# Residual rows of the expert tiles: loads moved from SyncE's queue to ScalarE's queue

**Profile.** One profiled execution on the slowest core, in us unless ns is written; L12 is line 12 of the kernel. 1 busy time (PEld: TensorE's weight loads), 2 busy tenths in 40 slices (PEclk: granted clock), 3 DMA queues, 4 the chain that ended last, 5 costly groups with the idle time before them and its releaser, 6 DMA issues. The chain is left out here.

```text
span 648.0 us, 23355 instructions
## 1 busy us (share of the span) xinstructions
PE 534.9 (83%) x8307; PEld 441.4 (68%) x8307; DVE 527.5 (81%) x1599; ACT 449.0 (69%) x1397; POOL 433.1 (67%) x852
## 2 busy tenths in 40 slices
PE   3789878899999999999999999985139988989981
PEld 1567666677777767777777777663139988989981
DVE  5879959988988988989889889885718878877871
ACT  3778768778778788787787787863126766766760
POOL 3611938888687686876876877847726766666663
PEclk9789879999999999999999999997559999999996
DMA  7978801111111111111111111011035466554430
GB/s 219 277 262 290 269 23 26 45 44 48 49 35 48 58 27 53 53 32 49 44 44 53 27 53 54 17 36 52 26 86 124 115 124 114 130 114 110 98 66 0
DMA packets 94289, 54.98 MB, mean 85 GB/s; under 512 B 48074, under 2 KB 90477, under 8 KB 94178
## 3 DMA queue, kind: packets, MB, share of 16 engines
q1 hardware_dynamic: 75882, 27.50, 18.8%
q0 software_dynamic: 5984, 13.13, 6.3%
q10 hardware_dynamic: 12312, 12.87, 6.0%
HBM read 17.78 MB, written 27.55 MB: 70 GB/s over the span
## 5 line engine op out<-in xcount | busy, mean ns | idle before, releaser
L768 ACT ACTIVATE pr<-bS,nmax 128x128 f32<-128x128 f32 x512 | 138.6, 380 | 54.1 <-DVE nmax L929 53.9
L688 POOL DMA_INDIRECT out<-ysum,rows x91 | 101.8, 1119 | 62.0 <-DVE ysum L1122 44.5
L929 DVE TENSOR_REDUCE nmax<-bS 128x4 f32<-128x512 f32 x128 | 82.0, 684 | 1.8 <-PE bS L1198 1.7
L675 POOL DMA_INDIRECT slots<-pay,slot x64 | 64.3, 1005 | 19.0 <-issue 16.9
L1227 PE MATMUL bT<-ident,pr 128*128 128x128 f32 x512 | 69.7, 278 | 7.5 <-ACT pr L768 7.5
L1111 DVE TENSOR_TENSOR staged<-staged 128x512 f16<-128x512 f32 x91 | 63.9, 702 | 3.1
L1109 DVE CAST staged<-staged 128x512 f16<-128x512 f32 x91 | 39.9, 439 | 30.0 <-ACT staged L846 24.4
L1227 PEld LDWEIGHTS bT<-ident,pr 128*128 128x128 f32 x512 | 57.7, 144 | 9.6 <-ACT pr L768 9.6
L846 ACT ACTIVATE staged<-bQ,bcols 128x128 f32<-128x128 f32 x124 | 35.3, 368 | 37.2 <-PE bQ L353 37.2
L630 POOL TENSOR_SCALAR ve<-mv 128x4 f32<-128x4 f32 x15 | 3.5, 233 | 70.3 <-DVE mv L970 70.3
L353 PE MATMUL bV<-wa_hi,xT 128*128 128x128 f16 x256 | 38.8, 226 | 9.7 <-DVE hn L947 9.7
(11 more groups left out here) (272 smaller groups left out, 2032.4 us busy)
## 6 DMA issues: line engine op xcount, KB each, us to landing
slots<-blank ACTq DMA_DIRECT2D x5, 1496.0 KB, 6.2
rows<-slots SPq DMA_DIRECT2D x22, 264.0 KB
slots<-blank ACTq DMA_DIRECT2D x3, 1632.0 KB, 11.0
adj<-in_adj SPq DMA_DIRECT2D x32, 128.0 KB, 2.4
xs<-in_x SPq DMA_DIRECT2D x7, 512.0 KB, 6.9
staged<-slots SPq DMA_TRANSPOSE x91
out<-ysum,rows POOLq DMA_INDIRECT x91
staged<-in_L_ffn_W SPq DMA_DIRECT2D x1, 1024.0 KB
```

The lines of the kernel that those rows point to most:

```text
L675: nc.gpsimd.indirect_dma_start(slots[:, :], bass.IndirectOffsetOnAxis(slot[j % 2][:, b:b + 1], 0), pay[j % PAYS][:, b, :], None).then_inc( ...
L688: nc.gpsimd.indirect_dma_start(flat, bass.IndirectOffsetOnAxis(rows[i // SET % SETS][:, i % SET, D:D + 1].bitcast(U32), 0), ysum[k][:, :], ...
L768: last = nc.scalar.activation(pr[l][r][:, j, a, :], bS[j][:, a * T:(a + 1) * T], ACT.Exp, bias=nmax[l][r][:, j, a:a + 1])
L929: nc.vector.tensor_reduce(nmax[l][r][:, j, :], bS[j][:, :].rearrange("p (a k) -> p a k", k=T), axis=AX.X, op=ALU.max, negate=True).then_in ...
```

**Timings so far.**

| | before |
|---|---|
| median of 3 runs | 649.1 us (645.92 to 649.94) |
| profiled execution, its own time | 649.76 us |
| its span | 648.0 us |
| PE busy | 534.9 us (83%) |
| DVE busy | 527.5 us (81%) |
| ACT busy | 449.0 us (69%) |
| POOL busy | 433.1 us (67%) |
| start of the experts' first matmul | 480.87 us |
| residual loads issued by SP | 22, 264 KB each at most |

**Task.**

```python
x = x + gnn(layernorm(x), adj)          # two layers, 4 heads, output projection, relu
xf = layernorm(x)
gate_scores = xf @ Wg + bg
_, idx = top_k(gate_scores, 2)
mask = one_hot(idx, 8).sum(axis=-2)
h = gelu(einsum('td,edh->teh', xf, W1) + b1, approximate=False)   # D 128, hidden 256
y = einsum('teh,ehd->ted', h, W2) + b2
x = x + einsum('ted,te->td', y, mask)
```

**Patch.** The load of a set's residual rows is issued by ScalarE instead of SP. The first two sets are loaded before the loop over the tiles, and set m is loaded in the round of tile 4(m-1)+1, ahead of that tile's gelu, with the same waits on old scatters.

```diff
                     sp.dma_start_transpose(xrT[i % LOADS][:, :, :], slots[at, 0:D].bitcast(F16)).then_inc(xr_in[i % LOADS], 16)
-                    if i % SET == 0:
-                        m, end = i // SET, min(i + SET, TILES)
-                        for t in range(i - SETS * SET, i - (SETS - 1) * SET):
-                            if t >= 0:
-                                sp.wait_ge(out_done[t % SCATTERS], 16 * (t // SCATTERS + 1))
-                        sp.dma_start(rows[m % SETS][:, 0:end - i, :],
-                                     slots[i * SLOTS:end * SLOTS, D:2 * D + 4].rearrange("(a p) c -> p a c", p=SLOTS)
-                                     ).then_inc(rows_in[m % SETS], 16)
...
                 act.wait_ge(tab_set, 2)
                 held = {}
+
+                def load_rows(m):
+
+                    i, end = m * SET, min((m + 1) * SET, TILES)
+                    for t in range(i - SETS * SET, i - (SETS - 1) * SET):
+                        if t >= 0:
+                            act.wait_ge(out_done[t % SCATTERS], 16 * (t // SCATTERS + 1))
+                    act.dma_start(rows[m % SETS][:, 0:end - i, :],
+                                  slots[i * SLOTS:end * SLOTS, D:2 * D + 4].rearrange("(a p) c -> p a c", p=SLOTS)
+                                  ).then_inc(rows_in[m % SETS], 16)
+
+                load_rows(0)
+                load_rows(1)
                 for i in range(TILES):
+                    if i % SET == 1 and 2 <= i // SET + 1 < -(-TILES // SET):
+                        load_rows(i // SET + 1)
```

**Predicted.** TensorE was taken to bound the experts' part, waiting mostly for transposed rows. From 649.1 us, 5 us saved on those waits and 0.5 us added back gave 644.6 us, range 638.5 to 649.

**Outcome.** The edit cost 1.1% of the run time.

The changed kernel takes 655.62 us (median of 4 runs, 653.09 to 657.73) against 649.52 us (645.92 to 650.71) of the kernel before: a ratio of 1.0113, 95% interval 1.0076 to 1.015. It is slower by about 6 us, where 644.6 us had been forecast. The profiled execution took 655.12 us.

What follows compares the result with a forecast made beforehand.

Steps and rivals of the forecast that it cites:

- TensorE sets the pace of the experts' part: Experts' part: TensorE's matmul groups follow tile by tile, stopped mostly by late transposed rows; 7.3 us of waits, 500-640 us.
- Taking the loads out of SP's queue: SP's queue: without residual loads ahead of transposes, at most 7.3 us of TensorE's waits go; about 5 us expected.
- The discount of 30% for packets on another queue: Residual bytes still travel beside the transposes on another queue, so only about 70% of 7.3 us was expected: 5 us.
- ScalarE has room for the issues: ScalarE: 22 issues of some 0.47 us, about 10 us, mostly fit in its 13.9 us of waits for TensorE.
- The wait for old scatters costs under 1 us: ScalarE inherits SP's wait, met three times for 2.6 us; margin about the same, under 1 us back on TensorE.
- The way that I named for the other side: Scatters' completion stalls ScalarE in most of 22 sets by 1.6 us: +10 us, 659 us; slower had chance 0.10.
- Its price, 22 x 0.8 = 17.6 us for the stalls: About half of each 1.6 us ScalarE stall waited out by second-layer matmuls: 22 x 0.8 - 7 = +10 us.

**Why the prediction was wrong.**

The main cause of the measured slowdown is the wait for old scatters that came with the load into ScalarE's instruction stream. In the round of each set's second tile, ScalarE stands until the scatter of six tiles before has landed. With four buffers for the residual sets instead of three, so that the wait is for scatters four tiles older, the changed kernel took 640.61 us; with that wait put back by hand, and nothing else altered, 657.62 us. The wait is worth 17.0 us, against a gain of about 8 us that the moved loads bring.

- **TensorE sets the pace of the experts' part, and its stops come from transposes held behind residual loads on SP's queue: right.** Before, these were 7.3 us in 12 pieces between 500 and 640 us. Ten of them, 5.85 us, fall on the tile whose transpose stands right behind a load, the other two on the tile after it. In the changed kernel there is none in that stretch, but it is also slower; the better sign is the kernel with the load put into the set's fourth tile instead of its second, which is faster than the kernel before and has one such wait left, of 0.7 us.
- **Taking the loads out of SP's queue is worth about 5 us of at most 7.3: right in kind, and somewhat small.** Where the wait did no harm, the gain was 648.4 - 640.61 = 7.8 us with four buffers, and 648.4 - 640.03 = 8.4 us with the load two tiles later. The discount of 30% for packets on another queue was not called for, and the 7.3 us were no ceiling: with four buffers 3.2 us of waits for transposes were left, and the gain was 7.8 us all the same. On what such a move brings the Trainium skill ("DMA: Bandwidth & Descriptors", section "Issuing engines are not separate DMA queues") says that all issuing engines share the same 16 DMA engines and that issuing from several saves only the sequencer's time. The gain of about 8 us stays below what the 23 issues took SP, some 0.47 us each, about 11 us, and so agrees; no run here tells the issues from the packets and from the waits for scatters that left SP's queue with them.
- **ScalarE has room for the issues (22 by the prediction, 23 in the trace): right.** Where nothing holds it, the load is issued during the gelu of the tile before: with four buffers at 538.81 us, inside a gelu that ran from 538.67 to 539.81.
- **The wait for old scatters costs under 1 us, since SP met it three times for 2.6 us and the margin at the new place is about the same: wrong. This is the step that failed.** The margin is not about the same, and the trace of the kernel before has it. SP came to its 20 waiting loads 2.7 to 5.1 us after the start of the newest scatter that they wait for (median 3.9), so that it had to wait three times only. ScalarE's stream comes to the new place as soon as the gelu of the tile before begins, and in the kernel before that was 1.2 to 1.4 us after the same scatter's start in 19 of the 20 sets, when the scatter, at the 2.5 us that the changed kernel's scatters take, still needed over a microsecond to land. For set 9 it was 1.36 us in the one case and 3.23 us in the other (the lines stand below this list). Where the stream stands until the scatter lands, 0.90 us follow before the next gelu can start: the issue of 0.38 us and the register instructions that otherwise pass unseen. So in the changed kernel, in the round of tile 33, the scatter started at 533.46 us, the load was issued at 535.94, and the gelu began at 536.84, although TensorE had been done at 536.18. A wait in a queue that has only transposes to issue is no measure of the same wait in the stream of an engine that computes.
- **What the prediction does not have at all is the circle.** A gelu that is late delays VectorE's split, the split stands ahead of the add of two tiles before, the add delays its scatter, and that scatter is what the next load waits for. From the gelu of tile 33 to that of tile 37 it took 543.57 - 536.84 = 6.73 us for four tiles. With the load two tiles later in the set, four tiles took 6.23 us on average. A delay that returns to its own start in every set does not average out in slack; it becomes the pace, and in the changed kernel four tiles took 7.01 us on average. With the later load the same circle spans six tiles, and 6.73 us over six tiles (1.12 us each, an estimate) is well below the 1.56 us that a tile then took.
- **The way that I named for the other side, scatters stalling ScalarE in most sets, with 659 us: this is what happened**, at 655.62 us, and I had given it, with all else that ends slower by over 1%, one chance in ten. Its price, 22 x 0.8 = 17.6 us for the stalls, came close to the 17.0 us measured, but by luck: it was built on the longest single wait that SP met and on second-layer matmuls alone, while TensorE waited 9.4 us in the first layer and 7.5 us in the second, and no circle was in it. The chance deserved more: from a scatter's start to its landing 2.5 us pass, over one tile's time, and ScalarE's stream comes to the wait some 1.35 us after that start.

The three lines for set 9 in the kernel before are the scatter of tile 27, the gelu of tile 32 and the load by SP; 534.71 - 533.35 = 1.36 us and 536.58 - 533.35 = 3.23 us:

```profile
533.35 1.31 POOL L688 DMA_INDIRECT out<-ysum,rows  x1 [0.86 <-DVE ysum L1122]
...
534.71 1.14 ACT L846 ACTIVATE staged<-bO,bcols 128x128 f32<-128x128 f32 x4 [0.63 <-PE bO L353]
...
536.58 0.47 SPq L488 DMA_DIRECT2D rows<-slots  x1
```

That the wait is hidden in the profile is worth knowing: the changed kernel's waits have one row of ScalarE waiting for a scatter, a single wait of 1.1 us, though 20 loads stood at one. The load's row begins when the wait is over. The Trainium skill ("Perfetto Trace Analysis", section "Per-instruction lifecycle: what the profiler-reported window actually captures") says just this: a DMA instruction's semaphore wait is on the sequencer and outside its reported window, while a compute instruction waits in a queue of its own and leaves the sequencer free to go on. The traces here agree: an unheld load starts inside the gelu before it, a held one 2.35 to 3.94 us after a scatter's start (median 2.56), and the gelu behind it is put off.

With the loads on SP and only the wait added to ScalarE, the kernel before became 3.6 us slower (651.96 us). That shows the wait to do harm without the move. That it is so much less than 17 us fits a pace that the loads on SP already held down, four tiles in 6.67 us, but this was not tested apart.

**What to carry to other kernels.**

When a load moves to the queue of an engine that computes, its wait moves too, and everything behind it in that engine's stream is held: place the load where what it waits for has long been done, or give it one more buffer; here the 23 issues then cost nothing that shows. Do not judge the margin in tiles: read from the trace when the new engine's stream comes to the place, and when what it waits for has landed. Before moving it, follow what the wait needs back to the same engine. If that chain passes through the engine's own work of a few tiles earlier, it is a circle, and its length divided by the tiles that it spans must be below the pace of the bottleneck engine: here 6.73 us over four tiles, 1.68 us a tile, against 1.56.

**What the runs showed of the hardware.**

- ScalarE's stream ran ahead of its arithmetic by most of a tile: for the changed kernel's load of set 2, which waits for no scatter, the issue began at 487.85 us, 0.01 us after the first of the four activations ahead of it, and those activations took 1.15 us together (487.84 to 488.99), as without a load.
- The same load took 0.465 us (median) to issue from SP, and from ScalarE 0.379 us in the changed kernel and 0.396 us with the load two tiles later. The median transpose issue on SP was 1.246 us before, 1.168 us in the changed kernel and 1.243 us with the load two tiles later: taking the loads out of SP's queue did not by itself shorten it.
- The ten waits behind a load in the kernel before were 0.16 to 1.44 us, where the load's issue took some 0.47 us. In the longest of them the transpose behind the load itself took 2.61 us to issue, where the median is 1.246; why is not shown.
